# Leaving out 23 products of ones in a fused attention and expert kernel

**Profile.** The page is one execution under the profiler, slowest core; times in us unless marked ns, Lnnn a source line. Parts: engine busy times, 40 slices in busy tenths (PEclk is TensorE's granted clock), DMA queues, the critical chain, the costliest instruction groups (busy, mean ns, idle before and its releaser), DMA issues.

```text
span 118.5 us, 2494 instructions; the slowest of 8 cores (115.6 to 118.5 us)
## 1 busy us (share of the span) xinstructions
PE 106.4 (90%) x825; PEld 96.5 (81%) x825; DVE 74.9 (63%) x288; ACT 58.4 (49%) x147; POOL 47.7 (40%) x85
## 2 busy tenths in 40 slices
PE   6969980599996999999999999999999999999770
PEld 6958780497785998999999778999889999899740
DVE  5564984036997794791689773387985566604552
ACT  4065182052517969448766224656526657336220
POOL 7529930034095027478007676201959303400000
PEclk9996798555899999999998899999999999999995
DMA  3888999700000000000000000000010001000011
GB/s 79 199 244 228 287 265 340 306 36 3 4 4 0 6 0 3 0 6 3 0 0 3 6 0 0 0 0 0 7 43 0 0 0 44 11 0 0 6 44 44
DMA packets 2887, 6.58 MB, mean 56 GB/s; under 512 B 432, under 2 KB 1710, under 8 KB 2618
## 3 DMA queue, kind: packets, MB, share of 16 engines
q1 hardware_dynamic: 2682, 5.77, 16.3%
q0 software_dynamic: 192, 0.65, 1.7%
HBM read 5.86 MB, written 0.52 MB: 54 GB/s over the span
## 4 chain that ended last, share of the span: by engine, by line
PE 67%; DVE 14%; DMA 7%; issue 4%; POOL 3%; ACT 1%; SPq 1%; DVEq 0%; POOLq 0%
PE pb L1325 23%; PE pb L1315 7%; DMA er<-least 7%; PE pb L1317 6%; PE pb L1316 6%; PE pa L1188 4%; PE pa L1347 3%; PE pa L1345 2%; PE pa L1230 2%; PE pa L1174 2%; POOL rstd L421 2%; PE pa L1162 2%; PE pa L1295 2%; DVE xbd L1027 1%; PE pb L1162 1%
## 5 line engine op out<-in xcount | busy, mean ns | idle before, releaser
L631 ACT ACTIVATE hT<-pb,prm 128x256 f32<-128x256 f32 x64 | 26.9, 471 | 16.4 <-PE pb L1317 16.1
L1325 PE MATMUL pb<-w2s,hT 128*128 128x128 f32 x256 | 34.0, 277 | 0.0
L1325 PEld LDWEIGHTS pb<-w2s,hT 128*128 128x128 f32 x256 | 31.4, 193 | 0.2 <-ACT hT L631 0.2
L981 DVE SCALAR_TENSOR_TENSOR acc<-pb,wr,acc 128x128 f32<-128x128 f32 x56 | 17.2, 343 | 17.8 <-PE pb L1325 17.7
L1315 PE MATMUL pb<-xnh,w1l 128*128 128x256 f32 x64 | 20.8, 325 | 0.0
L1317 PE MATMUL pb<-xnh,w1h 128*128 128x256 f32 x64 | 18.1, 282 | 0.0
L1316 PE MATMUL pb<-xnl,w1h 128*128 128x256 f32 x64 | 18.0, 282 | 0.0
L1315 PEld LDWEIGHTS pb<-xnh,w1l 128*128 128x128 f32 x64 | 12.2, 191 | 1.1 <-issue 0.8
L1316 PEld LDWEIGHTS pb<-xnl,w1h 128*128 128x128 f32 x64 | 12.2, 191 | 0.0
L1317 PEld LDWEIGHTS pb<-xnh,w1h 128*128 128x128 f32 x64 | 12.1, 189 | 0.0
L476 POOL TENSOR_TENSOR w1l<-w1f,w1h 128x512 fp32r<-128x512 f32 x4 | 5.4, 1375 | 14.0 <-ACT w1h L592 14.0
(11 more groups left out here) (185 smaller groups left out, 213.3 us busy)
## 6 DMA issues: line engine op xcount, KB each, us to landing
w1f<-in_w SPq DMA_DIRECT2D x1, 1024.0 KB, 14.8
w2s<-in_w SPq DMA_DIRECT2D x1, 1024.0 KB, 10.7
vbd<-in_ctx_v SPq DMA_DIRECT2D x1, 792.0 KB, 8.9
out<-res SPq DMA_DIRECT2D x4, 128.0 KB, 1.7
er<-in_er_in POOLq DMA_DIRECT2D x1, 420.0 KB, 15.1
xs<-in_x SPq DMA_DIRECT2D x1, 384.0 KB, 4.7
gmat<-in_gens SPq DMA_DIRECT2D x1, 384.0 KB, 6.2
cT<-in_ctx_t SPq DMA_DIRECT2D x1, 384.0 KB, 7.4
```

The lines of the kernel that those rows point to most:

```text
L631: a.activation(hT[:, e % 2, f, :], pb[:, f, 0:T], ACT.Gelu, bias=b1[:, HF * e + f:HF * e + f + 1]).then_inc(s_h, 1)
L981: ins = v.scalar_tensor_tensor(out=acc[:, par, c, :], in0=product, scalar=weight, in1=acc[:, par, c, :], op0=ALU.mult, op1=ALU.add)
L1325: ins = m.matmul(pb[:, 2 + e % 2, D * c:D * c + D], hT[:, e % 2, f, P * c:P * c + P], w2s[:, HF * e + f, :], start=(f == 0), stop=(f == HF ...
```

**Timings so far.**

| quantity | value |
|---|---|
| time, median of 3 | 120.75 us (120.69 to 121.32) |
| span of the profiled execution, slowest core | 118.5 us (cores: 115.6 to 118.5) |
| busy TensorE, VectorE, ScalarE, GpSimd | 90%, 63%, 49%, 40% of the span |
| chain that ended last | TensorE 67%, VectorE 14%, DMA 7%, GpSimd 3% |
| products of ones, L1253 | 46 records (two for each product), 8.4 us busy |
| mean granted TensorE clock of the core | 0.924 |

**Reference program.**

```python
# cross attention: q = layernorm(x), k = v = context
log_fg = log_sigmoid(fg)                    # gates: [q, k, v] @ kernel + bias
log_D  = cums[..., :, None] - cums[..., None, :] + ig[..., None, :]      # masked
D      = exp(log_D - max_log_D)
C      = (q @ k.T / sqrt(DH)) * D
h      = C / (max(|C.sum(-1)|, exp(-max_log_D)) + eps) @ v
x      = x + headnorm(h) * outnorm_weight
# experts
xn     = layernorm(layernorm(x)) * ln_gamma + ln_beta
abel   = gelu(xn @ abel_w + abel_b)
w      = softmax of the top 2 of xn @ moe_gate_w + moe_gate_b
moe    = sum over 8 experts of w_e * (gelu(xn @ ew1_e + eb1_e) @ ew2_e + eb2_e)
moe    = moe @ expm(gens[0]) @ expm(gens[1]) @ expm(gens[2])
gate   = sigmoid([abel, moe] @ gc_w + gc_b)
x      = x + xn0 + abel * (1 - gate) + moe * gate       # xn0: the outer layernorm
```

**Change tried.** The four calls of `warm_up`, the function, its tile of ones, the memset that filled it and its semaphore are left out.

```diff
-WARM_UPS = 10
-FILL = 6
...
-        warm = sb("warm", [P, P])
...
-        s_warm = sem("s_warm")
...
-            v.memset(warm[:, :], 1.0).then_inc(s_warm, 1)
...
-            def warm_up(products, bank):
-
-                pe.wait_ge(s_warm, 1)
-                for _ in range(products):
-                    m.matmul(pb[:, bank, 0:P], warm[:, :], warm[:, :], start=True, stop=True)
-
...
-            warm_up(WARM_UPS, 3)
             pe.wait_ge(s_first, 16)
             transposes(0)
-            warm_up(1, 3)
             gates(0)
...
             scores(1)
-            warm_up(FILL, 2)
             each(exp_join, 0)
             least_normalizer(1)
-            warm_up(FILL, 2)
             exponents(1)
             norm_t(0)
```

**Outcome.** Run time went up by 3.1%.

The kernel after took 124.37 us (124.08 to 124.81), the one before 120.72 us in the same comparison: 1.0311 times as long, 95% interval 1.0270 to 1.0353. That is 3.7 us more and lies above the forecast range.

What follows compares the result with a forecast made beforehand. An early VectorE and GpSimd chain ending in a transfer, then the norm on VectorE, and TensorE from 36.68 us set the pace. Counting 0 for the start and 1.9 us lost at half clock, it predicted 122.5 us, between 121.2 and 123.6.

Steps and rivals of the forecast that it cites:

- The start costs nothing: Start, 11 products ahead of the first gates: early work ends perhaps 1 to 2 us later, slack takes it up; counted 0.
- The clock falls between 33 and 37 us: Around the exponential's last steps: without 12 products, real products fill 31% of 30.73 to 36.68 us, so clock falls to 1.2 GHz.
- Nothing starts earlier or later before the norm: 30.73 to 34.91 us: removing the 12 products, 1.60 us twice, starts nothing on the path earlier, as TensorE waits for VectorE's norm.
- The low clock lasts until 40 or 41 us, a loss of 1.9 us: From 36.68 us, where TensorE sets the pace: half the time at half clock is lost, (40.5 - 36.7) / 2 = 1.9 us.
- Nothing gives it back later: After the low clock: the 1.9 us loss stays, as TensorE is nearly always busy until 110 us.
- The range: Whole kernel: 121.2 to 123.6 us, from a loss of 0.6 to 2.9 us with the slowest of eight cores somewhat worse or better.

**Why the prediction missed.**

The forecast was 122.5 us, slower, with a range up to 123.6; measured were 124.37 us. The direction and the mechanism held: the products of ones had kept TensorE's clock up, and without them the work behind them ran at half of it. One term of the sum, the length of the low clock, was too small by more than half.

- **The start costs nothing: right in the amount.** The 11 products ahead of the first gates were said to lie in the slack before a transfer. With them alone left out the kernel took 120.55 us beside 120.35, ratio 0.9993 (0.9958 to 1.0027), so at most 0.3 us. The reason was right only in part: on three of eight cores the slowed early products then stood on the chain into that transfer, but it started and landed within about the same spread as before.
- **The clock falls between 33 and 37 us: right, within a microsecond.** The argument was that only some 31% of the stretch ahead of the norm would be real products. In the kernel after, the granted clock fell to its lower level, 1.2 GHz, on all eight cores, between 32.2 and 36.0 us. The main cause of the measured outcome is this: with the 12 products around the last steps of the matrix exponential left out alone, the kernel took 124.41 us, ratio 1.0337. With only the six of them right ahead of the second batch's exponents left out it took 124.12 us, and in the profiled execution of that kernel a core that kept the full clock ended at 118.7 us and one that lost it at 123.4 us.
- **Nothing starts earlier or later before the norm: right.** The transposes of the norm started at 36.45 us on the slowest core after and at 36.68 us before.
- **The low clock lasts until 40 or 41 us, a loss of 1.9 us: the step that failed.** It came back between 42.5 and 45.8 us; on the slowest core it was at half for over 9 us from the norm on. Up to the start of the second layer's first products (36.45 to 47.17 us, 10.72 us; before 36.68 to 42.99, 6.31 us) that is 4.4 us, not 1.9. That half of the low time is lost came out about right: half of the 9.4 us is 4.7. Only the length was wrong. It had been taken from a low stretch of 3.4 us at the start, without a reason for that one. The same trace held a longer one on the same core: low from 20.1 to 30.4 us, with TensorE busy nearly without a break from 22.2 us on, so 8.2 us of steady work before the clock was back. Half of 8.2 is 4.1 us, and 120.75 + 4.1 = 124.9 us, close to the 124.37 measured. This sum was made with the result known.
- **Nothing gives it back later: right.** Of the 4.4 us the spans of the slowest cores show 3.7 (118.5 to 122.2 us). 0.2 us are the earlier norm. The other 0.5 us are chance of the profiled execution before: from the second layer on, its core 1 took 75.5 us, with a clock of 0.81 from 63.5 to 67.4 us, and the slowest core after took 75.0.
- **The range.** The time is that of the slowest of eight cores, whose low stretches differed by more than 3 us in their ends. The upper bound allowed 2.9 us over before. In the trace of before, seven of eight cores had the clock back only 6.7 to 9.7 us after the first exponents had put TensorE to steady work, and half of that is 3.3 to 4.9 us; the eighth had it back after 5.5 us. In the kernel after, the eight cores lost 3.1 to 4.4 us between the norm and the second layer.

The Trainium skill, page "TensorE: Matmul & The Clock Gate", section "HAM oscillation — how this bites in real kernels", describes bursts of products with waits between them, after which each burst starts at the lower clock, and advises against long idle gaps. The trace agrees: in the kernel before, TensorE of core 1 waited 4.22 us for a transfer, and the work behind it, from 22.16 us, ran at the half clock until 30.4 us. As to the gaps it shows more: where only the six products ahead of the exponents were left out, core 2 was idle for no more than 0.46, 0.95 and 1.20 us at a time ahead of and around the fall of its clock at 36.7 us. Several short waits were enough.

Two things are left open. One is why the clock stayed low for so long although TensorE was recorded busy in every microsecond of 37 to 44 us. No run told apart whether it is the kind of work there (transposes, products of 70 rows, short products) or something else. The other is why, in one execution of one program, one core kept its clock and seven lost it.

**What to carry to other kernels.**

Products that compute nothing can be worth their place: 12 of them, 3.2 us of TensorE in a stretch where it waits for other engines anyway, save 3.7 us behind it, and 11 others in the same kernel, with a wait for a transfer behind them (4.22 us on the slowest core), save nothing that could be measured (at most 0.3 us). Ask of each fill what TensorE does after it: a clock that falls costs only if it is still low when TensorE sets the pace. And take the length of a low stretch from those that TensorE spent at work, on all eight cores, and then from the longest of them, since the slowest core sets the time.

**What the runs showed of the hardware that was not expected.**

- **A TensorE that is recorded busy does not get the clock back soon.** Before, core 1 was busy from 22.2 us and got the full clock at 30.4. After, core 2 was busy from 36.45 and got it at 45.8. In the kernel after, the second low stretch lasted 6.8 to 13.6 us on the eight cores. In the kernel with the first six of the later products left out core 6 was low from 21.4 to 38.5 us.
- **The first clock row of a trace can be wrong.** With the 11 products at the start left out the slowest core's granted clock reads 1.00 up to 20 us, yet products of the same shape start 0.43 us apart at 10 us and 0.22 us apart at 14 us. The spacing of equal products, a factor of two, tells more of the clock there than the row, which seems to hold only from the first recorded change.
- **A third value of the clock.** Core 1 of the kernel before in a window of 1 us (the granted clock is the third figure from the end):

```profile
64.00:65.00 1.00, 1.00 (x9) 1.00 (x9) 1.00 (x5) 0.88 (x4) 0.92 (x4) 0.81 0.00 0
```

Cores 0 and 1 show 0.81 for nearly 4 us in dense work, and no core in the five other profiled executions shows it. From the second layer on these two cores took 75.6 and 75.5 us, and the cores of the other die 74.9 to 75.1. The Trainium skill, page "TensorE: Matmul & The Clock Gate", section "Seeing it yourself", tells of a limiter of peak current that takes a whole die to 13/16 of the clock, which is 0.81. The value agrees; the reach does not, as cores 2 and 3 of the same die kept 1.00 there. That it was this limiter is not shown.
- **A fill can turn against itself.** With the first six of the later 12 products left out, two cores ran the other six wholly at half the clock. They took 2.93 us in place of 1.60 and held up the norm behind them: it started 16.5 us after the first exponents in place of 14.5.
